# A new order of the units of work on four engines, with the attention division's buffers placed on the gate-up buffer

**Profile.** The page is one execution under the profiler, slowest core; times in us unless marked ns, Lnnn a source line. Parts: engine busy times, 40 slices in busy tenths (PEclk is TensorE's granted clock), DMA queues, the critical chain, the costliest instruction groups (busy, mean ns, idle before and its releaser), DMA issues.

```text
span 372.8 us, 4856 instructions; the slowest of 8 cores (365.9 to 372.8 us)
## 1 busy us (share of the span) xinstructions
PE 303.3 (81%) x1758; PEld 221.5 (59%) x1758; DVE 231.6 (62%) x410; ACT 168.3 (45%) x345; POOL 82.8 (22%) x71
## 2 busy tenths in 40 slices
PE   3796468673684995895987989986999999999997
PEld 2664234221252662553564856665888888879996
DVE  1635979779969578999467382385362502487571
ACT  1128473795412421570235107517587051486760
POOL 0150335543527325351102020002000101100000
PEclk9989588879685899898569999995899999999999
DMA  7925688885371323230000000000042020022230
GB/s 193 244 83 63 140 170 166 146 159 167 66 198 46 62 62 62 33 63 0 2 0 3 0 0 2 0 2 0 15 157 65 0 63 3 0 78 94 65 88 24
DMA packets 15652, 25.94 MB, mean 70 GB/s; under 512 B 1864, under 2 KB 12276, under 8 KB 15628
## 3 DMA queue, kind: packets, MB, share of 16 engines
q1 hardware_dynamic: 15628, 25.63, 29.6%
HBM read 25.12 MB, written 0.51 MB: 69 GB/s over the span
## 4 chain that ended last, share of the span: by engine, by line
PE 57%; DVE 21%; ACT 7%; DMA 6%; issue 5%; POOL 3%; SPq 0%; DVEq 0%; ACTq 0%; POOLq 0%
PE P L539 14%; DVE ring L1139 7%; PE P L544 6%; PE P L545 5%; PE P L606 5%; DMA bc<-state_rows 4%; DVE P L1130 4%; DVE mf L1186 2%; PE P L743 2%; PE P L767 2%; PE P L768 2%; PE P L766 2%; POOL ring L1268 2%; PE P L691 2%; DMA pT<-in_patches 2%
## 5 line engine op out<-in xcount | busy, mean ns | idle before, releaser
L606 PE MATMUL P<-ring,ident 128*128 128x462 f32 (+1 forms) x128 | 64.2, 634 | 30.0 <-POOL ring L1268 30.0
L1268 POOL TENSOR_TENSOR ring<-ring,bc 128x846 f32<-128x846 f32 x32 | 58.5, 1828 | 84.6 <-DVE P L1130 77.2
L1139 DVE TENSOR_TENSOR_SCAN ring<-abar,P 128x852 f32<-128x852 f32 x32 | 61.6, 1925 | 0.7
L606 PEld LDWEIGHTS P<-ring,ident 128*128 128x128 f32 x128 | 25.7, 218 | 56.9 <-POOL ring L1268 42.5
L776 ACT ACTIVATE abar<-dt,negA 128x282 f32<-128x282 f32 x96 | 43.2, 522 | 26.7 <-DVE ring L1139 23.0
L1130 DVE TENSOR_TENSOR P<-zu,bc 128x846 f32<-128x846 f32 x32 | 33.5, 1048 | 7.1 <-DMA bc<-state_rows 4.7
L776 ACT ACTIVATE ge<-P,vec 128x282 f32<-128x282 f32 x48 | 24.2, 510 | 20.1 <-PE P L747 20.0
L1247 POOL TENSOR_TENSOR sm<-sm,half 128x6 f32<-128x6 f32 (+1 forms) x8 | 9.5, 1189 | 105.9 <-DVE sm L949 46.0
L539 PE MATMUL P<-ew,ge 128*128 128x192 f32 (+1 forms) x144 | 25.3, 329 | 0.1
L539 PEld LDWEIGHTS P<-ew,ge 128*128 128x128 f32 (+1 forms) x144 | 20.3, 161 | 3.6 <-issue 1.0
L1186 DVE TENSOR_REDUCE mf<-P 71x6 f32<-71x846 f32 (+1 forms) x16 | 15.8, 1029 | 9.6 <-PE P L655 9.6
(11 more groups left out here) (191 smaller groups left out, 624.1 us busy)
## 6 DMA issues: line engine op xcount, KB each, us to landing
bc<-state_rows SPq DMA_DIRECT2D x32, 282.0 KB, 5.4
ew<-in_ew SPq DMA_DIRECT2D x6, 768.0 KB, 4.8
ew<-in_ew SPq DMA_DIRECT2D x6, 576.0 KB, 4.0
w_mw<-in_mw SPq DMA_DIRECT2D x1, 768.0 KB
pT<-in_cw SPq DMA_DIRECT2D x2, 288.0 KB, 3.7
w_mw<-in_mw SPq DMA_DIRECT2D x1, 576.0 KB
w_wgf<-in_wgf SPq DMA_DIRECT2D x1, 512.0 KB, 7.5
w_wup<-in_wup SPq DMA_DIRECT2D x1, 512.0 KB, 8.1
```

The lines of the kernel that those rows point to most:

```text
L606: last = mm(P[:, bank + i, 0:MD * GB * (cols.stop - cols.start)], ident[:, :], h[:, :, cols], start=(k == 0), stop=(k == S - 1))
L1139: T.tensor_tensor_scan(ring[:, j % NRING, :], abar[:, j % NABAR, :], bx_in_psum(), 0.0, ALU.mult, ALU.add).then_inc(s_h.sem, 1)
L1268: Q.tensor_tensor(v, v, b_or_c(j, 1), ALU.mult).then_inc(s_hc.sem, 1)
```

**Old kernel.**

| | before |
|---|---|
| time, median of 3 | 373.36 us |
| lowest of 3 | 372.58 us |
| the profiled execution | 374.57 us |
| its span on the slowest core (cores: 365.9 to 372.8) | 372.8 us |
| TensorE busy | 303.3 us (81%) |
| VectorE busy | 231.6 us (62%) |
| ScalarE busy | 168.3 us (45%) |
| GpSimd busy | 82.8 us (22%) |

**Reference program.**

```python
h = concat([patch_conv(x) + pos_emb, txt], axis=1)            # tokens
# part 1: a selective scan, then a gated MLP
a = rmsnorm(layernorm(h));  z = (a @ W_in.T) * sigmoid(a @ W_gate.T)
dt, Bm, Cm = ...            # from z;  A = -exp(A_log), 16 states, 384 channels
h_l = exp(dt_l * A) * h_(l-1) + dt_l * z_l * Bm_l             # over the tokens l
y = sum_s(h_l * Cm_l) + D_skip * z;  x = x + y @ W_out.T
x = x + (silu(hf @ W_gate_ffn.T) * (hf @ W_up.T)) @ W_down.T  # hf = rmsnorm(x)
# part 2: attention with 12 heads of 16, its softmax divided after the product with V
x = x + softmax(q k.T / 4) v @ out_w.T + out_b
# part 3: MLP
x = x + gelu(x @ mlp_w1 + b1) @ mlp_w2 + b2
# part 4: the best 2 of 4 experts, each computed for all tokens
out = x + sum_e comb[e] * (gelu(xm @ exp_w1[e] + b) @ exp_w2[e] + b)
```

**Patch.** The lists of units of all four engines are replaced by others. Group A's `m1`, `m2` and fourth transposition go to the other ring of PSUM banks. `cs` and `inverse`, the buffers of the attention division, lay on memory of the scans and the experts' second layer and now lie on the gate-up buffer `gf`. GpSimd's residual sums become units of their own, `h0w` and `h1x`, that can stand apart from the norms. Waits are added where group B writes a buffer that group A read. No computation is added or left out. (The list of ScalarE is cut here.)

```diff
@@ -120,7 +120,8 @@
         kind, g, k = unit
         if kind == "sum_s" and k:
             return self.sums[g], []
-        ring = kind in ("sum_s", "m1", "m2", "gate", "cbt", "b2", "e1", "eo") or (kind == "tr" and k >= 3)
+        ring = kind in ("sum_s", "gate", "cbt", "b2", "e1", "eo") or (kind == "tr" and k == 4)
+        ring = ring or (g == G - 1 and (kind in ("m1", "m2") or (kind == "tr" and k == 3)))
         n = BANKS[kind]
         at = self.at[ring] + self.at[ring] % n
         bank = (0 if ring else 4) + at % 4
@@ -150,36 +151,38 @@
 
 ORDER = {
     PE_: in_order(
-        "A.conv B.conv A.tr A.z*3 B.tr A.xp A.dt*3 B.z*2 A.sum_s B.z A.sum_s*3 B.xp A.sum_s*3 B.dt*3 A.sum_s*9 "
-        "A.wout*3 B.sum_s*2 A.tr B.sum_s A.gu*2 B.sum_s A.gu*2 B.sum_s*2 A.dn*3 B.sum_s*3 A.tr A.qp*3 A.v A.qk "
-        "B.sum_s A.qk*5 B.sum_s A.qk*4 B.sum_s A.qk*2 A.v*2 A.S A.v B.sum_s A.S*2 B.sum_s A.S*5 A.mt A.pl B.sum_s "
-        "A.mt A.S2*2 B.sum_s A.S2*2 A.pl B.wout*3 A.ctx A.S2*4 B.tr A.sum B.gu*4 A.ctx B.dn A.sum B.dn*2 A.ow*3 "
-        "A.tr B.tr A.m1 B.qp*3 B.v B.qk*2 A.m1 B.qk*4 A.m1 B.qk*5 A.m1 B.qk B.v*2 B.S B.v A.m1 B.S*2 A.m1 B.S "
-        "A.m2 B.S*2 A.m2 B.S*2 A.m2 B.mt B.pl B.S2*2 A.tr B.S2*2 A.gate B.mt A.e1*3 A.cbt A.e1*2 A.b2*3 A.e1 "
-        "B.ctx A.e1*2 B.sum A.e1*4 B.pl A.eo B.S2*2 A.eo*2 B.S2*2 A.e1*4 B.ctx A.e1*2 B.sum A.eo*2 B.ow*3 A.eo "
-        "B.tr A.e1*2 B.m1*6 A.e1*2 B.m2*3 A.e1*2 A.eo*3 B.tr A.eo B.gate A.eo B.e1*6 B.cbt A.eo B.b2*3 B.e1*6 "
-        "B.eo*3 B.e1*6 B.eo*3 B.e1*6 B.eo*6"),
+        "A.conv B.conv A.tr A.z*3 B.tr A.xp A.dt*3 B.z*3 A.sum_s B.xp A.sum_s B.dt*3 A.sum_s*14 A.wout*3 "
+        "B.sum_s*3 A.tr B.sum_s A.gu*2 B.sum_s A.gu B.sum_s A.gu B.sum_s*2 A.dn*3 B.sum_s*2 A.tr A.qp*3 B.sum_s*2 "
+        "A.qk*8 B.sum_s A.qk*4 A.v B.sum_s A.S*2 B.sum_s A.S B.sum_s A.S*2 A.mt A.v A.pl A.S*3 A.S2 A.mt A.S2 "
+        "A.pl A.S2*2 B.wout A.ctx B.wout A.sum A.S2 B.wout A.S2*3 A.v*2 A.ctx B.tr A.sum B.gu*4 A.ow*2 B.dn A.ow "
+        "B.dn A.tr B.dn A.m1*6 B.tr A.m2*3 B.v*4 B.qp*3 A.tr B.qk*4 A.gate B.qk*4 A.e1 B.qk*3 A.e1 B.qk A.e1*2 "
+        "B.S*2 A.e1 B.S A.e1 B.S A.e1 B.S A.e1*2 B.mt A.e1*2 B.pl B.S A.e1 B.S2 A.cbt B.S2 A.b2*2 B.S2*2 B.S*2 "
+        "B.ctx B.mt A.b2 A.eo B.pl B.sum A.eo B.S2 A.eo B.S2*2 A.e1 B.S2 A.e1*2 B.ctx A.eo B.sum A.e1*3 A.eo "
+        "B.ow*3 A.eo B.tr A.e1*2 B.m1*6 A.e1 B.m2*3 A.eo A.e1*3 A.eo B.tr A.eo*2 B.gate B.e1*4 A.eo B.e1 B.cbt "
+        "B.b2*3 B.e1 A.eo B.e1 B.eo B.e1*2 B.eo B.e1*2 B.eo B.e1*3 B.eo B.e1 B.eo B.e1 B.eo B.e1*5 B.eo B.e1 B.eo "
+        "B.e1*2 B.eo*4"),
...
     DVE_: in_order(
         "A.conv A.norm A.scale B.conv A.x1 B.norm B.x1 B.scale A.z*3 A.dt*3 A.dtend A.bx A.rec A.bx B.z A.rec "
-        "A.bx B.z A.rec A.bx B.z A.rec A.bx A.rec A.bx A.rec A.bx A.rec A.bx A.rec A.bx A.rec A.bx A.rec A.bx "
-        "A.rec A.bx A.rec A.bx A.rec A.bx A.rec A.bx A.rec B.dtend A.bx A.rec B.bx B.rec B.bx B.rec A.y B.bx "
-        "A.wout*3 B.rec A.norm B.bx B.rec A.scale B.bx B.rec B.bx A.gu B.rec B.bx A.gu*2 B.rec B.bx A.gu A.dn "
-        "B.rec B.bx A.dn*2 B.rec B.bx A.norm A.x3 A.scale B.rec B.bx B.rec B.bx A.qp*3 B.rec B.bx B.rec B.bx "
-        "B.rec B.bx A.S B.rec B.bx A.S*7 B.rec A.pl B.y A.w1 A.pl B.wout A.w1 B.wout*2 B.norm B.scale A.sum "
-        "B.gu*4 B.dn A.sum B.dn*2 B.norm A.ow*3 B.scale B.x3 B.qp*3 B.S*4 A.m2 B.S*2 A.m2 B.S*2 A.m2 A.norm B.pl "
-        "A.scale A.xs A.gate A.top A.cbt A.b2*3 B.sum B.pl A.w1 A.eo*3 A.w1 B.sum A.eo*2 B.ow*3 A.eo B.m2*3 "
-        "B.norm A.eo B.scale A.eo*2 B.xs A.eo B.gate B.w2 A.eo B.top B.gl*3 B.cbt B.gl*3 A.eo B.b2*3 B.w2 B.gl*4 "
-        "B.eo B.w1 B.eo B.gl*2 B.eo B.gl*3 B.w1 B.eo B.gl B.eo B.gl*2 B.eo B.w2 B.gl*5 B.eo B.gl B.w2 B.eo*5"),
+        "A.bx B.z*2 A.rec A.bx A.rec A.bx A.rec A.bx A.rec A.bx A.rec A.bx A.rec A.bx B.dtend A.rec A.bx A.rec "
+        "A.bx A.rec A.bx A.rec A.bx A.rec A.bx A.rec A.bx A.rec A.bx A.rec B.bx B.rec B.bx B.rec A.y B.bx A.wout "
+        "B.rec A.wout*2 A.norm B.bx B.rec A.scale B.bx B.rec B.bx B.rec B.bx B.rec A.gu B.bx B.rec A.gu*2 B.bx "
+        "B.rec A.gu B.bx B.rec A.dn*2 B.bx A.dn A.norm B.rec A.scale B.bx B.rec B.bx B.rec A.qp*3 B.bx B.rec B.bx "
+        "B.rec B.bx B.rec A.S*3 A.x3 A.S*2 B.y A.pl A.S*3 A.w1 A.pl A.w1 B.wout*2 A.sum B.wout B.norm B.scale "
+        "A.sum B.gu*4 A.ow*2 B.dn A.ow B.dn*2 B.norm B.x3 B.scale A.m2*3 A.norm A.scale B.qp*3 A.xs A.gate B.S*4 "
+        "A.top B.S B.pl B.S A.cbt A.w1 A.b2*2 B.S*2 A.b2 A.w1 A.eo B.pl B.sum A.eo*3 B.sum A.eo B.ow*3 A.eo "
+        "B.m2*3 B.norm A.eo B.scale A.eo*2 B.xs A.eo B.w2 B.gate B.gl*3 B.top A.eo B.cbt B.gl B.b2 B.gl B.b2*2 "
+        "B.gl A.eo B.w2 B.gl B.eo B.w1 B.gl*2 B.eo B.gl*2 B.eo B.gl*3 B.eo B.w2 B.gl B.eo B.w1 B.gl B.eo B.gl*4 "
+        "B.eo B.gl B.w2 B.gl B.eo B.gl*2 B.eo*4"),
     POOL_: in_order(
-        "A.norm B.norm A.acc A.hc*16 B.hc*2 A.norm B.hc*7 A.norm B.hc*7 B.norm*2 A.x5 A.norm B.x5 B.norm")}
+        "A.norm B.norm A.acc A.hc*16 B.hc*2 A.norm B.hc A.h0w B.hc*7 A.norm B.hc*6 B.norm B.h0w A.x5 B.norm "
+        "A.norm A.h1x B.x5 B.norm B.h1x")}
...
         cl = gf[:, 0:MD, :]
+        cs, inverse = (cut(gf[:, :, :].rearrange("p a n -> p (a n)"), MC * L * i, MC, L) for i in range(2))
...
-                 ("combT", 1, (N,), F32), ("cs", 1, (MC, L), F32), ("gr", 1, (2, NT, NEXP * NEXP), F32)]
-        later, places, o = {}, {}, aligned(scans_at)
+                 ("combT", 1, (N,), F32), ("gr", 1, (2, NT, NEXP * NEXP), F32)]
+        later, o = {}, aligned(scans_at)
-            places[name] = o
-        ge_hi, second_hi, first_hi, x_hi, x_lo, twice, x_all = (later[n] for n, _, _, _ in parts[:-3])
-        combT, cs, gr = later["combT"][0][0:NEXP, :], later["cs"][0], later["gr"][0]
-        inverse = at(places["second_hi"], "inverse", 128, MC, L, dtype=F32)
+        ge_hi, second_hi, first_hi, x_hi, x_lo, twice, x_all = (later[n] for n, _, _, _ in parts[:-2])
+        combT, gr = later["combT"][0][0:NEXP, :], later["gr"][0]
...
                 elif kind == "gu":
+                    if g and k == 0:
+                        act.wait_ge(s_wd.sem, s_wd.at(g - 1))
+                        act.wait_ge(s_ctx.sem, s_ctx.at(g - 1))
                     act.wait_ge(s_gu.sem, s_gu.at(g, k + 1))
                     A(gf[:, k, :], P[:, bank, 0:N], ACT.Tanh, scale=0.5).then_inc(s_tg.sem, 1)
                 elif kind == "qp":
+                    if g and k == 0:
+                        act.wait_ge(s_qk.sem, s_qk.at(g - 1))
                     act.wait_ge(s_qp.sem, s_qp.at(g, k + 1))
                     A(qk_hi[:, k, :], P[:, bank, 0:N], ACT.Identity).then_inc(s_hi.sem, 1)
                 elif kind == "qk":
                     is_k, dst, m = q_or_k(k)
+                    if g and k == 0:
+                        act.wait_ge(s_S2.sem, s_S2.at(g - 1))
                     act.wait_ge(s_qk.sem, s_qk.at(g, k + 1))
                     kw = {"bias": V("kone")} if is_k else {}
                     A(dst[:, m, :, 0:L], tok(P[:, bank, 0:N]), ACT.Identity, **kw).then_inc(e_qk.sem, 1)
                 elif kind == "v":
                     n = LH[k % 2][1]
+                    if g and k == 0:
+                        act.wait_ge(s_cx.sem, s_cx.at(g - 1))
                     act.wait_ge(s_v.sem, s_v.at(g, k + 1))
                     A(vaug[0:n, k, :].rearrange("p (h w) -> p h w", w=VW)[:, :, 0:HD],
                       P[0:n, bank, 0:E].rearrange("p (h w) -> p h w", w=HD), ACT.Copy).then_inc(e_v.sem, 1)
                 elif kind == "mt":
+                    if g and k == 0:
+                        act.wait_ge(s_nm.sem, s_nm.at(g - 1))
                     act.wait_ge(s_mt.sem, s_mt.at(g, k + 1))
                     A(mT[:, 0:L], P[0:2 * H, bank, 0:L], ACT.Copy).then_inc(e_mt.sem, 1)
                 elif kind == "S2":
                     kh, hg = divmod(k % 4, 2)
                     n = LH[kh][1]
+                    if g and k == 0:
+                        act.wait_ge(s_m2.sem, s_m2.at(g - 1))
+                    elif k == 4:
+                        act.wait_ge(s_cx.sem, s_cx.at(g, 1))
                     act.wait_ge(s_S2.sem, s_S2.at(g, k + 1))
                     dst = pT[0:n, kh * H + 6 * hg:kh * H + 6 * hg + 6, :].rearrange("p (a c) l -> p a c l", a=2)
                     src = P[0:n, bank:bank + 2, 0:3 * LE].rearrange("p a (c l) -> p a c l", l=LE)
@@ -1180,6 +1195,8 @@
                     sample, i = divmod(k, 4)
                     q, hg = divmod(i, 2)
                     n = LH[q][1]
+                    if g and k == 0:
+                        dve.wait_ge(s_mt.sem, s_mt.at(g - 1))
                     dve.wait_ge(s_S.sem, s_S.at(g, k + 1))
                     dst = mf[0:n, sample, q, :].rearrange("p (m a) -> p a m", a=2)[:, :, 3 * hg:3 * hg + 3]
                     src = P[0:n, bank:bank + 2, 0:3 * LE].rearrange("p a (c l) -> p a c l", l=LE)[:, :, :, 0:L]
@@ -1196,6 +1213,8 @@
```

(44 more changed lines are left out.)

**Estimate beforehand.** VectorE and what feeds it were taken to bound the scan stage, TensorE everything from 190 us on. Terms of -6 - 3 + 1.5 + 1 = -6.5 us gave 367.0 us, range 360.5 to 373.5 us.

**After the run.** New time over old: 1.0102, so slower.

The kernel took 377.41 us (median of 4 runs, 375.49 to 392.75), before 373.36. The ratio is 1.0102 [1.0058, 1.0146]: slower by 1.0%. Some runs of nearly every kernel, the one of 392.75 us among them, were disturbed by the chip; the ratios, and the medians "of the runs that count" (for this kernel 377.2 us, from 375.49 to 377.82), leave them out.

A forecast was written before the change was run, and what follows sets the result against it.

The forecast's parts named there:

- Maxima behind the last scan and scan steps between the projection units save 6 us: Scan stage up to 190 us: of 12.8 us of VectorE waits (y addition, tanh, output projection), 6 us saved.
- Expert matmuls between group B's score blocks save 3 us: TensorE-bound phase behind the scan: about 3 us saved of its idle 8.2 us to 256 us and 1.1 us to 270.
- … and some of the clock of 0.74: Same phase: expert matmuls between group B's score blocks also save some of TensorE's low clock; no size in us given.
- The division stalls for 1.5 us: Both divisions share the gate-up buffer ahead of group B's gate-up evacuation: 1.5 us of a 2.8 us reciprocal lost.
- The query-key block costs 1 us: ScalarE takes group B's twelve query-key evacuations in one block with no MLP unit between: 1 us lost.
- strongest way to the other side: Division stall and query-key block each leave TensorE sparse and at low clock, eating the scan's gain: 376 us.

The follow-up runs named there:

- old middle: Changed kernel with the previous kernel's order from A's MLP transposition to B's router, three A.m1 ahead of B's transposition: 373.0 us (old tail), 378.8 us (new tail).
- the old tail behind the new middle: Changed kernel up to group B's router, from there group B's expert units in the previous kernel's order: 373.4 us (median of two runs that count).

**Why the prediction was wrong.**

The prediction said 367.0 us, from 373.4: 6 us from the scan stage, 3 us of TensorE's idle time behind it, less 1.5 us for the division and 1 us for the query-key block. The kernel took 377.4 us.

**The main cause: the new order of group B's last experts.** The prediction put it at nothing: it isn't in the sum at all. The old tail runs group B's first-layer units in blocks of six, and the first second-layer unit follows twelve of them. The new one puts it behind seven and the third expert's first behind 21 instead of 24, and so asks for results sooner than ScalarE and VectorE give them. With the new order everywhere but there, the kernel took 373.4 us against 377.2 with it (medians of the runs that count); with an old middle, 373.0 us with the old tail and 378.8 us with the new. From B's router to the last matmul the same work took 46.5 us on each core before, 45.2 us with the old tail behind the new middle, and 50.1 us in the mean after. Of the 4.9 us between the last two, TensorE's idle time is 3.2 us and half clock 0.4 us; 1.3 us is in matmuls at full clock, and why isn't resolved. The longest of TensorE's waits there, 1.9 us on the slowest core, comes from ScalarE standing 6.2 us at the third expert's second layer, with first-layer results in line behind it. That core and one more took 53.3 and 53.1 us, with the load landing 8.2 and 7.9 us after its issue; the other six took 48.8 to 49.7 us, with 5.1 to 6.0 us, so 2.3 us or more of the loss is there without the long stand. The Trainium skill ("TensorE: Matmul & The Clock Gate", Architectural detail) says that ScalarE and VectorE take their queues strictly first in, first out; the units that stood behind the 6.2 us agree. Yet this unit isn't the cause by itself: moved behind four more first-layer units it waited for nothing, TensorE waited 1.8 to 1.9 us at another matmul on every core, and the kernel took 378.6 us. The tail is what made the change slower, and not all of the miss: without it the kernel was still 6.4 us above the forecast. Which change of the tail's order would have to go first wasn't tried.

**"Maxima behind the last scan and scan steps between the projection units save 6 us": near in size, in part by luck.** At 200 us after the start, idle time and half clock together were 4.9 us less in the mean of the cores (75.5 against 80.4 us), at 155 us even 8.4. Only 2.8 of the 4.9 us are idle time, the rest is clock, which the term didn't count. The route was partly another: the wait ahead of the y addition (5.4 us) and on the tanh (4.0) went, but that on the output projection, forecast to shrink, grew from 3.4 to 7.6 us. The list of largest waits left out the second largest, 4.7 us on the scan's broadcast rows, which fell to 2.3; and the old order had all eight maxima ahead of the last scan step, seven of them in one block just ahead of it. In the median of the cores the last scan ended at 156 instead of 178 us, the output projection of B began at 173 instead of 187, its gate-up at 194 instead of 199: the lead shrank from 21 us to 14 and to 4, and what took it isn't resolved.

**"Expert matmuls between group B's score blocks save 3 us": right in size.** From 200 to 325 us TensorE idled 3.5 us less in the mean of the cores. Front and tail held alike (new front, old tail), the new middle against the old one left it idle 3.7 instead of 8.2 us there.

**"… and some of the clock of 0.74": wrong, and the term that ate the gain.** In the same stage the loss by half clock rose from 4.7 to 11.8 us. Before, TensorE ran at 1.2 GHz from 253 to 263 us; after, from 236 to 247 and from 260 to 274 us. Each time it had been busy only 5.05 and 4.54 of the 6 us ahead, and was dense while slow. With the same front and tail, the new middle alone brought 5.5 us more half clock against 4.5 us less idle time (12.4 for 6.9, 3.7 for 8.2 us, one execution each), and the time stayed at 373.4 against 373.0 us. The new expert units stand behind the gap, not in it: the first runs at 238.3 us, when the clock had fallen at 236, and at half clock its matmuls took 0.44 us instead of 0.29. The kernel with the old tail shows it without the tail's loss: on the slowest core TensorE idled 9.6 us less than before (59.9 of 373.0 us against 69.5 of 372.8) and was busy 9.8 us longer with the same 1758 matmuls, and the time was unchanged. That the gaps ahead bring the low clock on is supported for one stretch only: with 17 extra matmuls in and around both gaps the stretch from 260 us vanished on seven of eight cores (with four of them it shortened from 13.7 to 10.2 us), but the one from 236 us came on all eight although TensorE was busy 5.8 of the 6 us ahead of it. What sets it off stays open. The extra matmuls cost more than they gave (381.8 us).

**"The division stalls for 1.5 us": over-sized.** TensorE waited 0.4 us for it.

**"The query-key block costs 1 us": right in its wait, short in what follows.** TensorE waited 1.1 us for an evacuation in it, but as that wait ended, the 11 us at a clock of 0.53 had begun, over the rest of the block and the expert units in it. The wait isn't shown to be their cause: with the extra matmuls it was 0.2 us, and the low clock came all the same. The prediction had this as its strongest way to the other side, with 376 us: stall and block leaving TensorE sparse at its low clock. The time came near by luck in part: TensorE did run slow behind the start of the block, but the division left it waiting for 0.4 us only, and the clock by itself only cancelled the gain; the tail made the rest.

The sum in the mean of the cores: −4.9 (to 200 us), −3.5 idle and +7.1 half clock (to 325 us), +2.5 (behind it) make +1.2, and the mean span rose by 1.3 us, from 369.6 to 370.9. That is one execution of each; over all runs that count the mean of the cores was 368.8 us before (21 runs) and 370.9 after (4), and 367.6 with the old tail (2): a gain of about 1 us that the slowest core doesn't show. The slowest core decides, and its span rose by 3.2 us; it is one of three that ran at half clock from about 183 to 201 us as well, and one of two that did so at 353 to 359 us, behind the waits of the tail.

**What to carry to other kernels.**

Compare an order of units unit by unit to its end, not only where the change is announced: here the end, which the forecast had passed over, cost 3.8 us. Price a saved gap of TensorE together with the clock behind it; idle time saved and busy time gained by half clock can be the same 10 us. Give the other engines several units of lead before the first consumer: the order with twelve first-layer units of lead had one wait of 0.9 us or none, the one with seven had four to six, up to 1.9 us. Moving the one unit that waits for a load further back, on an engine that takes its list in order, isn't enough: here the stall came back in front of the unit's own consumer (378.6 us).

**What was not expected of the hardware.**

- In one execution of one program, on equal work, the cores took 366.8 to 376.0 us. They differ by which stretches they spend at half clock: the cores that ran at it from about 183 to 201 us as well (1, 3 and 5) took 373.5 to 376.0 us, the other five at most 371.6. Before, the cores took 365.9 to 372.8 us.
- With 12 extra matmuls between group A's scores, core 4 had no half clock from 155 to 233 us and a span of 368.3 us, while five cores of the same execution took 376.9 to 378.7 us. The same filler kept the clock up there on one core and not on the others.
- Of two loads of an expert's weights issued 0.4 us apart (342.37 and 342.75 us) the second landed after 8.2 us, on one other core after 7.9 us, and on the other six after 5.1 to 6.0 us. Before, with 5.6 us between them (339.85 and 345.44 us), they landed after 4.4 us at most, and after 4.9 us at most on any core.
- With its gap filled, so that TensorE was busy 5.83 of 6 us, the half clock from about 239 us came on all eight cores nevertheless.
